# Convolution weights with the channel outer and the row inner, and a spectral mix in two halves of channels

**Trace summary.** The page is one execution under the profiler, slowest core; times in us unless marked ns, Lnnn a source line. Parts: engine busy times, 40 slices in busy tenths (PEclk is TensorE's granted clock), DMA queues, the critical chain, the costliest instruction groups (busy, mean ns, idle before and its releaser), DMA issues.

```text
span 22641.3 us, 307594 instructions
## 1 busy us (share of the span) xinstructions
PE 15719.2 (69%) x79038; PEld 5359.2 (24%) x79038; DVE 15823.6 (70%) x13701; ACT 12827.4 (57%) x17451; POOL 14506.1 (64%) x7792
## 2 busy tenths in 40 slices
PE   6878777778777776666666666666666666666666
PEld 4242425152424241111111111111111111111111
DVE  3333323333333333999999999999999999999999
ACT  4646455555555554555555555555555555655655
POOL 0202020202020112999999999999999999999999
PEclk8988888889888887776767777767767767777667
DMA  0203030302021213545544554545555544554544
GB/s 23 64 21 69 16 71 14 76 15 70 20 67 24 61 29 99 165 165 164 165 165 163 166 165 164 166 165 163 166 165 163 167 164 163 167 165 162 167 165 156
DMA packets 838844, 2651.22 MB, mean 117 GB/s; under 512 B 172441, under 2 KB 208545, under 8 KB 828833
## 3 DMA queue, kind: packets, MB, share of 16 engines
q1 hardware_dynamic: 771488, 2599.19, 36.6%
q0 software_dynamic: 65536, 33.78, 0.8%
HBM read 2296.23 MB, written 50.59 MB: 104 GB/s over the span
## 4 chain that ended last, share of the span: by engine, by line
DVE 22%; issue 20%; POOL 11%; ACT 4%; DVEq 2%; PE 1%; POOLq 0%; DMA 0%; SPq 0%; ACTq 0%
DVE hs L1581 16%; POOL hc L1530 7%; DVE drive L1570 6%; POOL drive L1539 3%; ACT PSM L1327 1%; ACT L1327 1%; POOL dtx L1549 1%; PE PSM L1161 1%; DVEq L1580 1%; PE PSM L1178 0%; ACT L1435 0%; DVE ta L1604 0%; DVEq L1578 0%; ACT L1406 0%; ACT wm L1438 0%
## 5 line engine op out<-in xcount | busy, mean ns | idle before, releaser
L1581 DVE TENSOR_TENSOR_SCAN hs<-PSM,carry,drive 128x512 f32<-128x512 f32 x8208 | 9921.7, 1262 | 577.1 <-ACT PSM L1327 388.0
L1530 POOL TENSOR_TENSOR hc<-hs,cb 128x1024 f32<-128x1024 f32 x4104 | 9579.3, 2364 | 454.7 <-DVE hs L1581 424.5
L1161 PE MATMUL PSM<-hc,ident_m 64*64 64x512 f32 x32808 | 6411.6, 867 | 4574.4 <-POOL hc L1530 4552.8
L1327 ACT ACTIVATE PSM<-dt_,a_neg 128x512 f32<-128x512 f32 x8208 | 5563.8, 687 | 4039.1 <-DVE hs L1581 3966.9
L1539 POOL TENSOR_TENSOR drive<-dtx,bb 128x1024 f32<-128x1024 f32 x1539 | 3639.0, 2365 | 0.0
L1161 PEld LDWEIGHTS PSM<-hc,ident_m 64*64 64x64 f32 x32808 | 1222.3, 170 | 9323.0 <-issue 9314.6
L1570 DVE TENSOR_TENSOR drive<-PSM,bb 128x1024 f32<-128x1024 f32 x2565 | 3064.8, 1199 | 311.3 <-ACT PSM L1339 253.4
L519 POOL COPY scratch<-wcur 96x7840 f32<-96x7840 f32 x32 | 215.0, 6719 | 4186.2 <-DVE Gs L638 4186.2
L507 ACT ACTIVATE Gs<-PSF,b1sp,sp_f 128x1024 f32<-128x1024 f32 x1536 | 1793.1, 1201 | 1279.7 <-PE PSF L383 1279.4
L398 PE MATMUL PSF<-Gs,wmix 128*32 128x512 f32 x6144 | 2068.0, 620 | 1.0
L711 DVE SCALAR_TENSOR_TENSOR scratch<-PSF,b_s,scratch 128x512 f32<-128x512 f32 x512 | 384.4, 751 | 2200.8 <-PE PSF L398 2200.8
(11 more groups left out here) (183 smaller groups left out, 14125.9 us busy)
## 6 DMA issues: line engine op xcount, KB each, us to landing
bb<-bc_dram SPq DMA_DIRECT2D x2052, 512.0 KB, 4.9
cb<-bc_dram SPq DMA_DIRECT2D x2052, 512.0 KB, 4.1
scratch<-wmix SPq DMA_DIRECT2D x2560, 80.0 KB
wmix<-in_wsp_dram SPq DMA_DIRECT2D x32, 1200.0 KB, 5.4
scratch<-h SPq DMA_DIRECT2D x480, 80.0 KB
shuf<-x_dram SPq DMA_DIRECT2D x528, 32.0 KB
u<-shuf SPq DMA_DIRECT2D x260, 64.0 KB, 2.9
bc_dram<-bcs SPq DMA_DIRECT2D x65, 256.0 KB, 4.2
```

Source lines behind the costliest of these rows:

```text
L1161: m = nc.tensor.matmul(PS[cols, YB + a, :], ident_m[rows, rows], hc[rows, q % 4, dh, :], start=False, stop=False, skip_group_check=True, t ...
L1327: nc.scalar.activation(decay(q, dh), dt_[:, dh, :], ACT.Exp, scale=a_neg[:, q % PAIRS, 2 * (q // PAIRS) + dh:2 * (q // PAIRS) + dh + 1]).t ...
L1530: nc.gpsimd.tensor_tensor(hc[:, q % 4, :, :], hs[:, q % 4, :, :], row_of(cb, q), ALU.mult).then_inc(hc_done, 1)
L1581: v.tensor_tensor_scan(hs[:, q % 4, dh, :], decay(q, dh), drive[:, q % 4, dh, :], carry[:, q, dh:dh + 1], ALU.mult, ALU.add).then_inc(scan ...
```

**Starting point.**

| | us |
|---|---|
| median of 3 runs | 22679.94 |
| the profiled execution, its own time | 22642.88 |
| its span | 22641.3 |
| TensorE matmul busy | 15719.2 (69%) |
| VectorE busy | 15823.6 (70%) |
| ScalarE busy | 12827.4 (57%) |
| GpSimd busy | 14506.1 (64%) |

**Reference program.**

```python
def _spectral_conv(x, w1, w2):
    xf = jnp.fft.rfft2(x).reshape(Bb, G, WID, Hh, Wf)
    lo = jnp.einsum('bgixy,gioxy->bgoxy', xf[:, :, :, :M1, :M2], w1c)
    hi = jnp.einsum('bgixy,gioxy->bgoxy', xf[:, :, :, Hh - M1:, :M2], w2c)
    ...
    return jnp.fft.irfft2(out_ft.reshape(Bb, G * WID, Hh, Wf), s=(Hh, Ww))

h = _gconv1x1(h, fc0_w, fc0_b)
for i in range(4):
    h1 = _spectral_conv(h, sp_w1[i], sp_w2[i])
    h2 = _gconv1x1(h, w_w[i], w_b[i])      # grouped 1x1 convolution
    h = h1 + h2
    if i < 3:
        h = _gswish(h, betas[i])
```

**Patch.** The weights tile is turned: `colW` has the channel outer and the image row inner, and `rowW` is a view of it, so that the stationary operand of line 330 is read at a stride of 128 elements. GpSimd fills all of the convolution's part, in three pieces of 20, 40 and 20 channels (2560, 5120 and 2560 elements per partition), each as soon as what lay there has been read. The products and sums of the mix are kept in Gs and no longer in scratch. The mix is done for channels 0 to 5 and then for 6 to 9, each half with its own signal to TensorE. The spectra `fr` are stored with the input channel inner, and their negated copy is made by ScalarE out of PSUM and no longer by VectorE. ScalarE and VectorE share the 20 copies of row spectra in another order, 12 and 8 in place of 10 and 10.

```diff
+        inv_n = sb("inv_n", [128, NLAYER + 1])
...
-        tmp = scratch[:, 0:WID * KY * 2 * WID].rearrange("p (o k r i) -> p o k r i", o=WID, k=KY, r=2)
-        rowW = scratch[:, 0:HALF * CH].rearrange("p (y c) -> p y c", c=CH)
+        colW = scratch[:, 0:HALF * CH].rearrange("p (c y) -> p c y", y=HALF)
+        rowW = colW.rearrange("p c y -> p y c")
+        TMP0 = 3 * WID * KY
+        tmp = zflat[:, TMP0:TMP0 + WID * KY * 2 * WID].rearrange("p (o k r i) -> p o k r i", o=WID, k=KY, r=2)
-        fr = zflat[:, 0:3 * WID * KY].rearrange("p (a i k) -> p a i k", a=3, i=WID)
+        fr = zflat[:, 0:3 * WID * KY].rearrange("p (a k i) -> p a k i", a=3, k=KY)
-        MIXROWS = WID * KY * 2 * WID // CH
+        HTCOLS, F1COLS = 16 * PART // HALF, (16 * PART + CH * QUAD) // HALF
+        OHALF = [(0, 6), (6, WID)]
+        A_ROWS = {0: (0, 1, 2, 3), 1: (0, 1, 2, 3), 2: (0, 1), 3: (0,), 4: (0,)}
+        V_ROWS = {2: (2, 3), 3: (1, 2, 3), 4: (1, 2, 3)}
...
-            pe.wait_ge(o_ready, START + n + 1)
-            stand(pe)
             for o in range(WID):
+                for half, (lo, hi) in enumerate(OHALF):
+                    if o == lo:
+                        pe.wait_ge(o_ready, START + 2 * n + half + 1)
+                        stand(pe)
...
-            for part in range(2):
-                nc.scalar.activation(fr[:, part, :, :], fv[:, part, :, :], ACT.Copy,
-                                     scale=inv_q[:, bass.ds(l, 1)]).then_inc(f_copied, 1)
+            for part, of, inv in [(0, 0, inv_q), (1, 1, inv_q), (2, 1, inv_n)]:
+                m = nc.scalar.activation(fr[:, part, :, :].rearrange("p k i -> p i k"), fv[:, of, :, :], ACT.Copy,
+                                         scale=inv[:, bass.ds(l, 1)])
+            m.then_inc(f_copied, 1)
             for j in range(5):
                 act.wait_ge(i_ready, n * 5 + j + 1)
-                nc.scalar.copy(row_spectrum(j, 0), mixed_rows(j, 0))
-                nc.scalar.copy(row_spectrum(j, 1), mixed_rows(j, 1)).then_inc(s_act, 1)
+                for g in A_ROWS[j]:
+                    m = nc.scalar.copy(row_spectrum(j, g), mixed_rows(j, g))
+                m.then_inc(s_act, 1)
...
+                    def replicate(lo, hi):
+                        return nc.gpsimd.tensor_copy(colW[0:96, lo:hi, :],
+                                                     wcur[0:96, lo:hi, None].to_broadcast([96, hi - lo, HALF]))
                     pool.wait_ge(w_cur, n + 1)
+                    stand(pool)
+                    replicate(F1COLS, CH)
+                    pool.wait_ge(x_ready, (n + 1) * NYB)
+                    stand(pool)
+                    replicate(0, HTCOLS)
                     pool.wait_ge(g_ready, n + 1)
                     stand(pool)
-                    nc.gpsimd.tensor_copy(rowW[0:96, MIXROWS:HALF, :],
-                                          wcur[0:96, None, :].to_broadcast([96, HALF - MIXROWS, CH])).then_inc(w_rep, 1)
+                    replicate(HTCOLS, F1COLS).then_inc(w_rep, 1)
...
-                    v.tensor_scalar(fr[:, 2, :, :], fr[:, 1, :, :], -1.0, None, ALU.mult).then_inc(mixv, 1)
-                    v.wait_ge(mixv, mv0 + 1)
...
-                    product(0, 0, 0)
-                    product(1, 1, 2).then_inc(mixv, 1)
-                    gather(0).then_inc(mixv, 1)
-                    product(0, 0, 1)
-                    product(1, 1, 0).then_inc(mixv, 1)
-                    gather(1).then_inc(mixv, 1)
+                    for half, (lo, hi) in enumerate(OHALF):
+                        product(0, 0, 0, lo, hi)
+                        product(1, 1, 2, lo, hi).then_inc(mixv, 1)
+                        gather(0, lo, hi).then_inc(mixv, 1)
+                        product(0, 0, 1, lo, hi)
+                        product(1, 1, 0, lo, hi).then_inc(mixv, 1)
+                        gather(1, lo, hi).then_inc(mixv, 1)
...
+                        v.nop().then_inc(o_ready, 1)
-                    v.wait_ge(w_cur, n + 1)
-                    v.tensor_copy(rowW[0:96, 0:MIXROWS, :],
-                                  wcur[0:96, None, :].to_broadcast([96, MIXROWS, CH])).then_inc(s_vec, 1)
-                    for j in range(5):
+                    for j in V_ROWS:
                         v.wait_ge(i_ready, n * 5 + j + 1)
-                        v.tensor_copy(row_spectrum(j, 2), mixed_rows(j, 2))
-                        v.tensor_copy(row_spectrum(j, 3), mixed_rows(j, 3)).then_inc(s_vec, 1)
+                        for g in V_ROWS[j]:
+                            m = v.tensor_copy(row_spectrum(j, g), mixed_rows(j, g))
+                        m.then_inc(s_vec, 1)
```

More of the change, by code:

```diff
@@ L99, in fno_stage @@
         xc = [scratch[:, q * CHUNK:(q + 1) * CHUNK] for q in range(2)]
-        tmp = scratch[:, 0:WID * KY * 2 * WID].rearrange("p (o k r i) -> p o k r i", o=WID, k=KY, r=2)
-        tmp_flat = scratch[:, 0:WID * KY * 2 * WID].rearrange("p (m r) -> p m r", r=2 * WID)
-        rowW = scratch[:, 0:HALF * CH].rearrange("p (y c) -> p y c", c=CH)
+        colW = scratch[:, 0:HALF * CH].rearrange("p (c y) -> p c y", y=HALF)
+        rowW = colW.rearrange("p c y -> p y c")
         zflat = Gs[:, :, :, :].rearrange("p a c k -> p (a c k)")
+        TMP0 = 3 * WID * KY
+        tmp = zflat[:, TMP0:TMP0 + WID * KY * 2 * WID].rearrange("p (o k r i) -> p o k r i", o=WID, k=KY, r=2)
+        tmp_flat = zflat[:, TMP0:TMP0 + WID * KY * 2 * WID].rearrange("p (m r) -> p m r", r=2 * WID)
         G_flat = zflat[:, 0:CH * QUAD]
@@ L226, in _ @@
                     n = b * NLAYER + l
-                    sp.wait_ge(o_ready, START + n)
+                    sp.wait_ge(o_ready, START + 2 * n)
                     stand(sp)
@@ L231, in _ @@
                     sp.dma_start(wflat, wsp[l]).then_inc(wmix_in, 16)
-                sp.wait_ge(o_ready, START + (b + 1) * NLAYER)
+                sp.wait_ge(o_ready, START + 2 * (b + 1) * NLAYER)
                 sp.dma_start(w2_s.rearrange("p g m -> p (g m)"), w2f).then_inc(w12_in, 16)
@@ L323, in pe_layer @@
             pe.wait_ge(w_rep, n + 1)
-            pe.wait_ge(s_act, (n + 1) * 5)
-            pe.wait_ge(s_vec, (n + 1) * 6)
+            pe.wait_ge(s_act, (n + 1) * len(A_ROWS))
+            pe.wait_ge(s_vec, (n + 1) * len(V_ROWS))
             for k in range(NPAIR):
@@ L579, in _ @@
             v.wait_ge(setup_v, 8)
+            v.tensor_scalar(inv_n[:, :], inv_q[:, :], -1.0, None, ALU.mult)
             for l in range(1, NLAYER):
@@ L622, in _ @@
                 v.tensor_scalar(gnm[:, 0:1], gn[:, 0:1], gnsel_s[:, 0:1], None, ALU.mult).then_inc(mixv, 1)
-                v.wait_ge(mixv, (b * (2 + 8 * NLAYER)) + 1)
+                v.wait_ge(mixv, (b * (2 + 12 * NLAYER)) + 1)
                 v.tensor_scalar(gnm[:, 1:2], gn[:, 3:4], gnsel_s[:, 0:1], gnsel_s[:, 1:2],
                                 ALU.mult, ALU.add).then_inc(mixv, 1)
-                v.wait_ge(mixv, (b * (2 + 8 * NLAYER)) + 2)
+                v.wait_ge(mixv, (b * (2 + 12 * NLAYER)) + 2)
                 stand(v)
@@ L638, in _ @@
                     v.transpose(G_flat, F1).then_inc(g_ready, 1)
-                    v.wait_ge(f_copied, n * 2 + 2)
-                    mv0 = b * (2 + 8 * NLAYER) + 2 + l * 8
-                    v.tensor_scalar(fr[:, 2, :, :], fr[:, 1, :, :], -1.0, None, ALU.mult).then_inc(mixv, 1)
-                    v.wait_ge(mixv, mv0 + 1)
+                    v.wait_ge(f_copied, n + 1)
+                    mv0 = b * (2 + 12 * NLAYER) + 2 + l * 12
                     v.wait_ge(wmix_in, (n + 1) * 16)
[L646 to L649, removed]
@@ L651, in gather @@
-                    def gather(part):
-                        return v.tensor_reduce(oc[:, :, part * KY:(part + 1) * KY],
-                                               tmp_flat.rearrange("p (o k) r -> p o k r", o=WID),
-                                               AX.X, ALU.add)
-                    product(0, 0, 0)
-                    product(1, 1, 2).then_inc(mixv, 1)
-                    v.wait_ge(mixv, mv0 + 2)
-                    gather(0).then_inc(mixv, 1)
-                    v.wait_ge(mixv, mv0 + 3)
@@ L660, in _ @@
-                    product(0, 0, 1)
-                    product(1, 1, 0).then_inc(mixv, 1)
-                    v.wait_ge(mixv, mv0 + 4)
-                    gather(1).then_inc(mixv, 1)
[L664 to L668, removed]
@@ L669, in _, with product @@
-                    v.nop().then_inc(mixv, 1)
-                    v.wait_ge(w_cur, n + 1)
-                    v.tensor_copy(rowW[0:96, 0:MIXROWS, :],
-                                  wcur[0:96, None, :].to_broadcast([96, MIXROWS, CH])).then_inc(s_vec, 1)
-                    for j in range(5):
+                    def product(slot, w_part, f_part, lo, hi):
+                        f = fr[:, f_part, None, :, :].to_broadcast([128, hi - lo, KY, WID])
+                        return v.tensor_tensor(tmp[:, lo:hi, :, slot, :], wmix[:, w_part, lo:hi, :, :], f, ALU.mult)
@@ new lines, in gather @@
```

(21 more changed lines are left out.)

**After the run.** Change in run time: -1.5%.

The changed kernel takes 22327.97 us, median of 4 runs (22323.42 to 22333.93), against 22677.12 us for the kernel before, median of 4. The ratio is 0.9847, 95% interval 0.983 to 0.9865: faster by 349 us, 1.5%. The forecast was 22370 us with a range of 22260 to 22600.

A forecast was written before the change was run, and what follows sets the result against it. TensorE was taken to idle on a chain over VectorE in each of 32 spectral layers. Line 330 starting 10 us earlier, net 9.7 us a layer, saves 310 us: 22370 us forecast, range 22260 to 22600.

The forecast's parts named there:

- ScalarE negates, and the products can start about 2.9 us earlier: Start of the mix: VectorE's 3.19 us negation, which waited for GpSimd's copy, moves to ScalarE; products start about 2.9 us earlier.
- The halving: Mix of 14.8 us: six tenths of it, 8.9 us, release TensorE and the rest runs beside its matmuls; about 5.5 us.
- Faster products: Products of the mix: might run faster with contiguous spectra, making the 8.9 us before TensorE's release less; no size given.
- Contiguous copies of 512 elements: Copies of row spectra to colW: 0.68 us each in place of 1.02 us scattered, three or four us less of copying.
- GpSimd's earlier pieces delay VectorE: Before the mix: GpSimd's two earlier fill pieces may delay VectorE's copies and its transpose by a fraction of a us.
- Strided loads of weights stay hidden: Line 330: weight loads at a stride of 128 elements take about 205 ns, hidden under a matmul of about 216 ns.
- The way to the other side: Line 330: loads taking 306 ns would expose 90 ns 8192 times, 737 us, total about 23110 us; slower by over 0.2%: 0.17.
- The sum: Each spectral layer: line 330 starts 10 us earlier as gains don't add up in full; net 9.7 us, 310 us over 32.

**Why the prediction was right, and which step of it missed.**

The kernel became faster by 349 us (22677 to 22328 us) because TensorE gets the mixed modes 10.5 us sooner in each of 32 spectral layers: from the end of VectorE's transpose to the first matmul of the y transform it is 11.41 us in place of 21.89 us. This is 10.48 of the 11.72 us that a layer lost, and it divides into three, as means of the 32 layers. From the end of the transpose to the first product of the mix it is 4.01 us in place of 7.08 us. From there to the y transform, products of 1200 elements at 1405 ns in place of 2245 ns made 11.45 us of 14.81 us (read from the changed kernel with its mix undivided). The mix in two halves made 7.41 us of that. So the parts are 3.07, 3.36 and 4.04 us. A run shows each of them:

- Releasing TensorE after six of ten channels (4.04 us). With the mix undivided, the changed kernel takes 3.95 us more a layer (22437 us in all).
- Moving GpSimd's fill of the weights away from the mix (3.07 us, with the negation gone from VectorE). In the kernel before, this alone let the y transform start 2.88 us earlier (22583 us against 22652 us). In the changed kernel, one late fill of all 10240 elements costs 4.86 us a layer (22473 us).
- Storing the spectra with the input channel inner (3.36 us). Products of 720 elements take 905 ns, and 1406 ns with the mode inner; that costs the changed kernel 2.01 us a layer (22381 us), since only the first half's four products stand before the y transform there.

The turned tile of weights has its part at the other end. Turned back, it costs 3.38 us a layer (22444 us), but the change gained only about 1.2 us there: 0.50 us from the start of the y transform to the last stage, and 0.75 us in the last stage. Most of the difference, about 1.5 us, is what the new sharing costs with the slow copies: ScalarE's twelve take 12.15 us without a pause in that run, and the last stage comes 16.29 us after the start of the y transform, where it came 14.80 us after in the kernel before, with ten on each engine. This is read from the traces; no run changed the sharing alone.

So the undoings don't sum to 11.72 us (they make 14.2 us). The late fill undone has 10240 elements where the kernel before had 7840, and costs 4.86 us against the 3.07 us gained; the turned tile is dearer to undo than it was worth.

Point by point:

- **"ScalarE negates, and the products can start about 2.9 us earlier": the size was right, the cause wrong.** This is the step that failed. The negation did wait for GpSimd's copy, but I took the wait to be the negation's alone. With ScalarE negating in the kernel before and nothing else changed, the time was 22647 us against 22656 us, and the y transform started 0.36 us earlier: the first product then waited for GpSimd's copy. With the copy moved and the negation left on VectorE, 2.88 us were gained. That the forecast kept its size is luck: the same change also moves GpSimd's copy, and the prediction counted that only as a possible delay. The end of the copy (8239.63) was in the rows; that the next instruction would meet it too wasn't asked.
- **The halving, "about 5.5 us", less if products run faster: right in kind, high in size.** The faster products made the mix shorter, so less was left to hide: 4.04 us.
- **Faster products, named without a size: 3.36 us.** It was the largest term left out.
- **Contiguous copies of 512 elements, 0.68 us by estimate: 0.69 us on VectorE.** Three or four us less of copying were counted, cut to about 1.6 us as the gains were said not to add up (10 us in all, less 2.9 and 5.5). The last stage came only 0.50 us sooner behind the start of the y transform. Undoing the tile alone costs 3.38 us, but 1.56 us of that is in the last stage, where TensorE's clock is lower at the start, which the prediction didn't name.
- **The clock in the last stage.** It took 57.54 us in place of 58.29 us as a mean. In 19 of the 32 layers of the changed kernel TensorE kept the full 2.4 GHz over its wait of 2.6 us for the last copy, and the stage took 56.85 us; in the other 13 the clock fell to 1.2 GHz after the same wait, and it took 58.56 us. Before, with waits of 3.2 to 3.6 us, it kept the full clock in 3 layers.
- **GpSimd's earlier pieces delay VectorE "by a fraction of a us": nothing.** The part up to the transpose is 31.82 us in both kernels, and the transpose takes 2.85 us under GpSimd's copy.
- **Strided loads of weights stay hidden, 205 ns against a matmul of 216 ns: they took 214 ns and stayed hidden.** In layers at the full clock the stage took 56.85 us, with contiguous loads before 56.82 us. The matmuls of that stage have 382 ns in place of 386 ns as a mean. The way to the other side, loads of 306 ns (twice their time) and 737 us lost, didn't come. The estimate left 11 ns of room and the run left 2.
- **The sum.** 9.7 us a layer was forecast and 11.72 us measured. Up to the y transform 8.4 us were counted and 10.48 us came; behind it 1.6 us were counted and 0.50 us came; the last stage gave 0.75 us that wasn't counted, and 0.3 us of delay didn't come. The halving and the copies gave less than was counted, the products and the clock came on top: errors both ways, so that the total came near is in part luck.

What held VectorE back is stated by the Trainium skill, SBUF — State Buffer, under "Who interferes with whom": a VectorE instruction with two SBUF inputs contends with a GpSimd instruction that reads SBUF, one in a two-port mode contends with any, and whichever comes second waits to the end of the first; one with at most one SBUF input outside those modes doesn't contend. The traces agree: the product waited for the rest of a copy (6.29 us for a pair in place of 1.73 us, where GpSimd's copy wrote another tile than the product), the negation took 3.19 us in place of 0.22 us, and the transpose kept its 2.85 us. That the negation ran in a two-port mode no profile here shows; its long duration fits it.

**What to carry to other kernels.**

When an instruction ends at the same moment as one of another engine that it doesn't depend on, moving it away only hands the wait to its successor; move the long instruction, and look at what VectorE meets next. A consumer that waits for a whole result can start on its first part if the producer works in the consumer's order; with faster parts the gain shrinks, so sum it last. Before turning a tile for its writer, compare what the reader pays with what hides it: here 61 ns more a load went under a matmul of 216 ns, and the writers saved 0.33 and 0.44 us of each copy of about 1.01 us. What it costs to undo a part is not what the part gained: the turned tile cost 3.38 us a layer to undo and had gained about 1.2 us, because another part of the change leaned on it.

**What the runs showed of the hardware.**

- **A step between elements costs VectorE, ScalarE and weight loads time per element.** Writing 512 elements at a step of 80: 1019 ns against 692 ns contiguous on VectorE, 1014 against 574 ns on ScalarE. Reading one of two operands at a step of 12: 1406 against 905 ns for 720 elements, 0.70 ns more each. Loading 80 columns at a step of 128: 214 against 155 ns, 0.74 ns more each. The spectra that VectorE reads faster are written slower: ScalarE's copies of 120 elements at a step of 10 took 463 ns against 357 ns. The Trainium skill, SBUF — State Buffer, the note on cachelines under "Door 1: The DMA port swizzle", says that steps over four fp32 elements cross to a new line and pay; the runs agree for steps of 10, 12, 80 and 128.
- **The length of a wait alone didn't decide TensorE's clock behind it.** Each time the engine had run the y transform's last matmuls at the full granted clock. After a wait of 2.61 us, the same in all 32 layers, the clock stayed at 1.00 in 19 and fell to 0.50 in 13; after 3.2 to 3.6 us it stayed in 3 of 32, after 4.9 to 5.3 us in none. A fall cost 1.6 to 1.7 us of the stage. What else decides stays open.
- **GpSimd's copy rate doesn't depend on whether it repeats the inner or the outer axis.** 2560 elements took 2.32 us in both layouts.
